# Folded gate weights and bias kept on chip, with a new order of work, in an 8-core decoder layer

## What was changed

- The fold's result no longer goes through DRAM. ScalarE writes the high part of wg straight from PSUM, VectorE the low part (PSUM minus high part); wg, the bias row bg and the small tables get SBUF of their own for the whole kernel. The steps whigh.wg and wlow.wg, the store and the load are gone.
- The bias is folded as a row that stands on all 128 partitions: bv is spread to 128 columns and is the stationary side of 4 products with 328 columns, in place of 12 products with one column each, a store and a broadcast load.
- Each piece of the fold's two inputs is one DMA in place of two; slope and core constants are one DMA in place of two.
- The load of xT.4 waits for the fold and bias steps themselves, no longer for the copies out of PSUM.
- The order of every engine and of the DMA queue is new.

```diff
@@ ORDERS (heads of the lists; "..." where the rest of a list is left out)
     "PE": """
-        fold.0 fold.1 fold.2 fold.3 q.0.0 q.0.1 scores.0.0 ctxv.0 pT.0.0 scores.1.0 pv.0.0 ctxv.1 pT.1.0 aT.0 av.0
-        pv.1.0 q.1.0 q.1.1 ctxk.0 aT.1 foldb ctxk.1 ctxk.2 ctxk.3 av.1 scores.2.0 scores.2.1 scores.3.0 scores.3.1
-        pT.2.0 q.2.0 pT.2.1 q.2.1 pT.3.0 pT.3.1 pv.2.0 pv.2.1 scores.4.0 pv.3.0 pv.3.1 scores.4.1 aT.2 scores.4.2
...
+        fold.0 fold.1 fold.2 fold.3 q.0.0 q.0.1 ctxv.0 ctxk.0 scores.0.0 ctxk.1 ctxk.2 ctxk.3 scores.1.0
+        pT.0.0 ctxv.1 pv.0.0 foldb q.1.0 aT.0 pT.1.0 q.1.1 pv.1.0 scores.2.0 scores.2.1 scores.3.0 av.0
+        scores.3.1 aT.1 q.2.0 q.2.1 pT.2.0 pT.2.1 av.1 pT.3.0 pT.3.1 scores.4.0 pv.2.0 pv.2.1 scores.4.1
...
     "ACT": """
-        folded.0 folded.1 xT.0 whigh.wqk.0 whigh.wqk.1 xT.1 whigh.wqk.2 whigh.wqk.3 q.0.0 q.0.1 exps.0 xr.0 pT.0.0
-        exps.1 whigh.wva.0 whigh.wva.1 whigh.wva.2 whigh.wva.3 pT.1.0 aT.0 xr.1 xT.2 xT.3 q.1.0 q.1.1 ctxk.0 aT.1 xr.2
-        ctxk.1 ctxk.2 xr.3 ctxk.3 xT.4 exps.2 xT.5 xT.6 exps.3 pT.2.0 xT.7 q.2.0 pT.2.1 q.2.1 xr.4 xr.5 pT.3.0 pT.3.1
...
+        xT.0 xT.1 whigh.wqk.0 whigh.wqk.1 whigh.wqk.2 whigh.wqk.3 q.0.0 q.0.1 folded.0 folded.1 xT.2 ctxk.0
+        ctxk.1 exps.0 xr.0 ctxk.2 xT.3 xr.1 ctxk.3 pT.0.0 exps.1 pT.1.0 q.1.0 xT.4 whigh.wva.0 aT.0 q.1.1
+        whigh.wva.1 xr.2 whigh.wva.2 whigh.wva.3 xT.5 xT.6 xr.3 xT.7 exps.2 exps.3 q.2.0 aT.1 xr.4 q.2.1
...
     "DVE": """
-        xT.0 wlow.wqk.0 wlow.wqk.1 xT.1 wlow.wqk.2 wlow.wqk.3 q.0.0 q.0.1 scores.0.0 ctxv.0 pT.0.0 scores.1.0 att.0
-        wlow.wva.0 wlow.wva.1 wlow.wva.2 wlow.wva.3 ctxv.1 pT.1.0 aT.0 xT.2 out.0 xT.3 att.1 x1.0 q.1.0 mask q.1.1
...
+        xT.0 xT.1 wlow.wqk.0 wlow.wqk.1 wlow.wqk.2 wlow.wqk.3 q.0.0 q.0.1 folded.0 folded.1 ctxv.0 scores.0.0
+        scores.1.0 bv xT.2 pT.0.0 mask ctxv.1 xT.3 att.0 foldb pT.1.0 q.1.0 q.1.1 wlow.wva.0 wlow.wva.1
...
     "SP": """
-        load.small load.fold.0 load.fold.1 load.fold.2 load.fold.3 load.xT.0 load.wqk.0 load.xT.1 load.wqk.1 load.ctx
-        load.ctxv load.xr.0 load.wva.0 load.res.0 load.xr.1 load.xT.2 load.xT.3 load.res.1 load.ctxk load.rows
-        load.xr.2 load.xr.3 store.fold load.xT.4 load.xT.5 load.xT.6 load.xT.7 load.xr.5 load.xr.4 store.x1.1
...
+        load.fold.0 load.xT.0 load.fold.3 load.fold.1 load.fold.2 load.xT.1 load.wqk.0 load.wqk.1 load.small
+        load.ctx load.ctxv load.ctxk load.xT.2 load.xT.3 load.res.0 load.xr.0 load.xr.1 load.rows load.xr.2
+        load.res.1 load.wva.0 load.xT.4 load.xT.5 load.xT.6 load.xr.3 load.xr.5 load.xT.7 load.xr.4 load.res.2
...
@@ load of xT.4
                         sp.wait_ge(kT_kept, C)
                         sp.wait_ge(vm_kept, 2)
-                        sp.wait_ge(fold_kept, 2)
-                        sp.wait_ge(fold_b_kept, 1)
+                        sp.wait_ge(fold_full, C)
+                        sp.wait_ge(bg_ready, 1)
@@ the store (SyncE) is gone
-                elif name == "store" and what == "fold":
-                    sp.wait_ge(fold_kept, 2)
-                    sp.dma_start(folded_d.rearrange("(c p) n -> p c n", p=P), folded[:]).then_inc(fold_stored, 16)
...
@@ one load for each piece of the fold
-                    sp.dma_start(fold_wg[:, d, :], a["gate_wT"][rows, :]).then_inc(fold_in[d], 16)
-                    sp.dma_start(fold_wv[:, d, :], a["ffn_wv"][rows, :]).then_inc(fold_in[d], 16)
+                    sp.dma_start(fold_in[:, d, :], a["gate_wT_wv"][rows, :]).then_inc(fold_loaded[d], 16)
@@ TensorE, foldb
-                    for j in range(GB):
-                        cols = slice(j * P, min(GW, (j + 1) * P))
-                        for d in range(C):
-                            last = pe.matmul(out[0:cols.stop - cols.start, j:j + 1], fold_wg[:, d, cols], fold_bv[:, d:d + 1],
-                                             start=(d == 0), stop=(d == C - 1))
+                    for d in range(C):
+                        last = pe.matmul(out[:, 0:GW], bv_wide[:, d, :], fold_wg[:, d, :], start=(d == 0), stop=(d == C - 1))
@@ TensorE, first scores step
                     if count(*key) == 1:
-                        pe.wait_ge(fold_kept, 2)
+                        pe.wait_ge(wg_lo, 2)
@@ ScalarE, folded
-                    act.activation(folded[:, banks, :], scores[:, banks, 0:GW], ACT.Copy).then_inc(fold_kept, 1)
+                    act.activation(wg[0][:, banks, :], scores[:, banks, 0:GW], ACT.Copy).then_inc(wg_hi, 1)
@@ VectorE
+                elif name == "folded":
+                    banks = slice(2 * at[0], 2 * at[0] + 2)
+                    dve.wait_ge(wg_hi, at[0] + 1)
+                    dve.tensor_tensor(wg[1][:, banks, :], scores[:, banks, 0:GW], wg[0][:, banks, :].bitcast(F32),
+                                      ALU.subtract).then_inc(wg_lo, 1)
+                elif name == "bv":
+                    dve.wait_ge(bv_in, 16)
+                    dve.tensor_copy(bv_wide[:], fold_bv[:].unsqueeze(2).broadcast_to([P, C, P])).then_inc(bv_spread, 1)
```

More of the change, by code:

```diff
@@ new lines @@
+        pT.0.0 ctxv.1 pv.0.0 foldb q.1.0 aT.0 pT.1.0 q.1.1 pv.1.0 scores.2.0 scores.2.1 scores.3.0 av.0
+        scores.3.1 aT.1 q.2.0 q.2.1 pT.2.0 pT.2.1 av.1 pT.3.0 pT.3.1 scores.4.0 pv.2.0 pv.2.1 scores.4.1
+        pv.3.0 scores.4.2 scores.5.0 scores.5.1 aT.2 pv.3.1 av.2 scores.5.2 aT.3 q.3.0 q.3.1 pT.4.0 pT.4.1
+        av.3 scores.6.0 scores.6.1 scores.6.2 pv.4.0 pT.4.2 pT.5.0 pv.4.1 scores.6.3 pT.5.1 pT.5.2 pv.4.2
+        pv.5.0 scores.7.0 scores.7.1 scores.7.2 scores.7.3 aT.4 pv.5.1 pT.6.0 pv.5.2 pT.6.1 av.4 pT.6.2 pv.6.0
@@ new lines @@
+        pv.6.1 pT.6.3 x1T.0.0 pv.6.2 aT.5 x1T.0.1 pv.6.3 av.5 pT.7.0 xq.0.0 pT.7.1 pT.7.2 pv.7.0 xs.0.0.0
+        xs.0.0.1 pv.7.1 pT.7.3 xs.0.1.0 aT.6 pv.7.2 pv.7.3 av.6 aT.7 xq.0.1 x1T.1.0 x1T.1.1 av.7 xpT.0.0.0
+        xs.0.1.1 xpT.0.0.1 xpT.0.1.0 xs.0.2.0 ends.0.0 xs.0.2.1 xq.1.0 xpT.0.1.1 xpv.0.0 xpT.0.2.0 xs.0.3.0
+        ends.0.1 ends.0.2 xs.0.3.1 xpT.0.2.1 xpv.0.1 xs.1.0.0 xpT.0.3.0 xs.1.0.1 xpv.0.2 xpT.0.3.1 xs.1.1.0
+        xs.1.1.1 ends.0.3 xpT.1.0.0 xq.1.1 ends.1.0 xpT.1.0.1 xpv.0.3 xpT.1.1.0 xs.1.2.0 xs.1.2.1 xpv.1.0
@@ new lines @@
+        xpT.1.1.1 xs.1.3.0 xs.1.3.1 xpT.1.2.0 wo.0.0 ends.1.1 wo.0.1 ends.1.2 xpT.1.2.1 xpv.1.1 xpT.1.3.0
+        xpT.1.3.1 xpv.1.2 ends.1.3 x1T.2.0 x1T.2.1 xpv.1.3 x2T.0.0 xq.2.0 gate.0.0 xs.2.0.0 xs.2.0.1 x2T.0.1
+        wo.1.0 xs.2.1.0 wo.1.1 xpT.2.0.0 xs.2.1.1 xq.2.1 xpT.2.0.1 x1T.3.0 gate.0.1 ends.2.0 x1T.3.1 xs.2.2.0
+        xs.2.2.1 xpT.2.1.0 xpT.2.1.1 xpv.2.0 xq.3.0 xq.3.1 ends.2.1 ends.2.2 xs.2.3.0 xpT.2.2.0 xpT.2.2.1
+        xs.2.3.1 xs.3.0.0 x2T.1.0 x2T.1.1 xs.3.0.1 xpv.2.1 xpv.2.2 xpT.2.3.0 xpT.2.3.1 xs.3.1.0 ends.2.3
@@ new lines @@
+        gate.1.0 gate.1.1 xpT.3.0.0 xpT.3.0.1 xs.3.1.1 xpv.2.3 xpT.3.1.0 hT.0.0 xs.3.2.0 xs.3.2.1 hT.0.1
+        yv.0.0 yw.0.0 ends.3.0 xs.3.3.0 xs.3.3.1 xpv.3.0 xpT.3.1.1 xpT.3.2.0 wo.2.0 xpT.3.2.1 ends.3.1 wo.2.1
+        ends.3.2 hT.1.0 xpv.3.1 yv.0.1 xpT.3.3.0 xpT.3.3.1 yw.0.1 ends.3.3 xpv.3.2 x2T.2.0 x2T.2.1 xpv.3.3
+        yv.1.0 yw.1.0 wo.3.0 gate.2.0 gate.2.1 hT.1.1 x2T.3.0 wo.3.1 yv.1.1 yw.1.1 x2T.3.1 gate.3.0 gate.3.1
+        yv.2.0 hT.2.0 hT.2.1 yv.2.1 yw.2.0 yw.2.1 yv.3.0 hT.3.0 hT.3.1 yv.3.1 yw.3.0 yw.3.1
@@ L152 @@
[L152 to L161, removed]
@@ new lines @@
+        pT.2.0 pT.2.1 pT.3.0 xr.5 exps.4 pT.3.1 aT.2 aT.3 q.3.0 q.3.1 pT.4.0 pT.4.1 exps.5 pT.4.2 pT.5.0
+        exps.6 pT.5.1 pT.5.2 aT.4 xr.6 pT.6.0 whigh.wq.0 whigh.wq.1 whigh.wq.2 whigh.wq.3 xr.7 pT.6.1 pT.6.2
+        pT.6.3 x1T.0.0 aT.5 x1T.0.1 exps.7 keys pT.7.0 xq.0.0 pT.7.1 pT.7.2 xe.0.0.0 xe.0.0.1 aT.6 pT.7.3 aT.7
+        xq.0.1 x1T.1.0 x1T.1.1 xe.0.1.0 xpT.0.0.0 xpT.0.0.1 xpT.0.1.0 xe.0.1.1 xe.0.2.0 ends.0.0 xe.0.2.1
+        xq.1.0 xpT.0.1.1 xpT.0.2.0 oT.0.0 ends.0.1 ends.0.2 xe.0.3.0 xpT.0.2.1 xe.0.3.1 xpT.0.3.0 oT.0.1
@@ new lines @@
+        xe.1.0.0 xpT.0.3.1 xe.1.0.1 xpT.1.0.0 ends.0.3 xe.1.1.0 xq.1.1 ends.1.0 oT.0.2 xpT.1.0.1 xe.1.1.1
+        xpT.1.1.0 oT.0.3 xe.1.2.0 xe.1.2.1 xpT.1.1.1 xpT.1.2.0 oT.1.0 xe.1.3.0 xe.1.3.1 ends.1.1 ends.1.2
+        xpT.1.2.1 x2.0.0 oT.1.1 xpT.1.3.0 xpT.1.3.1 ends.1.3 x1T.2.0 x1T.2.1 oT.1.2 x2T.0.0 x2.0.1 oT.1.3
+        xq.2.0 xe.2.0.0 xe.2.0.1 xe.2.1.0 x2T.0.1 xpT.2.0.0 xq.2.1 xpT.2.0.1 x1T.3.0 xe.2.1.1 x1T.3.1 ends.2.0
+        xpT.2.1.0 xpT.2.1.1 xe.2.2.0 xe.2.2.1 oT.2.0 tanh.0 x2.1.0 xq.3.0 x2.1.1 ends.2.1 ends.2.2 xq.3.1
@@ new lines @@
+        xpT.2.2.0 xpT.2.2.1 xe.2.3.0 x2T.1.0 x2T.1.1 gate_exp.0 xe.2.3.1 oT.2.1 xpT.2.3.0 xpT.2.3.1 xe.3.0.0
+        xe.3.0.1 oT.2.2 ends.2.3 xe.3.1.0 xpT.3.0.0 xpT.3.0.1 hT.0.0 xpT.3.1.0 oT.2.3 hT.0.1 xe.3.1.1 xe.3.2.0
+        xe.3.2.1 ends.3.0 tanh.1 ye.0.0 xpT.3.1.1 gate_exp.1 xpT.3.2.0 oT.3.0 ends.3.1 xpT.3.2.1 xe.3.3.0
+        hT.1.0 ends.3.2 xe.3.3.1 x2.2.0 xpT.3.3.0 xpT.3.3.1 x2.2.1 ends.3.3 oT.3.1 ye.0.1 x2T.2.0 x2T.2.1
+        oT.3.2 oT.3.3 ye.1.0 x2.3.0 tanh.2 x2T.3.0 hT.1.1 x2.3.1 gate_exp.2 ye.1.1 x2T.3.1 tanh.3 hT.2.0
@@ L165 @@
```

(71 more changed lines are left out.)

112 lines of the change are left out of this document (29 added, 83 removed).

## The computation

```python
scores = einsum('bqe,bke->bqk', x @ W_qk, x) * SCALE + (kpos - qpos) * slope   # causal
x = layernorm(x + softmax(scores) @ (x @ W_v.T))
x = layernorm(x + cross_attention(x, ctx, mask) @ Wo.T)          # 16 heads of 32
V = x @ Wv.T + bv                                                # feed-forward part
r = V @ Wg.T + bg                                                # 8 gate scores
pv = einsum('epd,nd->nep', Wp, V)                                # 8 x 8 prototypes
c = sqrt(sum(pv * pv, -1)) / sqrt(P)
s = ln(r, g_r, b_r) + sigmoid(alpha) * ln(c, g_c, b_c)
w, sel = softmax of the top 2 of s
delta = sum over experts e: w_e * (silu(V @ W1[e].T + b1[e]) @ W2[e].T + b2[e])
x = layernorm(x + V + delta)
```

## The kernel as it stood

| what | value |
|---|---|
| time, median of 3 runs | 405.58 us (405.2 to 405.89) |
| span of the profiled execution, slowest core (core 7) | 418.1 us |
| span of core 0 in the same execution | 403.6 us, clock 0.968 |
| median of cores 0 to 3 | 402.7 us, clock 0.968 |
| median of cores 4 to 7 | 417.8 us, clock 0.906 |
| core 7: busy TensorE / VectorE / ScalarE / GpSimd | 384.3 / 218.5 / 173.4 / 124.8 us |
| core 7: DMA moved | 28.95 MB |

### Profiler output for the unedited kernel

How to read it: one execution, slowest core, us unless ns; L and a number is a source line. 1 busy time by engine, 2 the same in 40 slices (tenths; PEclk the granted TensorE clock), 3 DMA queues, 4 the chain that set the end, 5 groups by cost and what they waited for, 6 DMA issues and landing times.

```text
span 418.1 us, 6414 instructions; the slowest of 8 cores (402.2 to 418.1 us)
## 1 busy us (share of the span) xinstructions
PE 384.3 (92%) x2120; PEld 322.6 (77%) x2120; DVE 218.5 (52%) x743; ACT 173.4 (41%) x468; POOL 124.8 (30%) x210
## 2 busy tenths in 40 slices
PE   3678899959999999999999999899999999999894
PEld 2476489839888988888888997586999878778673
DVE  0142751325322333233663667998578889546863
ACT  1322602125212131212731768876396885722211
POOL 8302212200400050001300334765253465425531
PEclk9969777876888888888999999999999999999999
DMA  6999100058000140010600039000110000010001
GB/s 165 306 304 292 55 0 3 2 152 274 1 2 0 52 151 0 2 37 15 201 26 2 25 108 273 7 27 26 27 27 0 2 4 24 4 50 0 27 25 75
DMA packets 20095, 28.95 MB, mean 69 GB/s; under 512 B 2528, under 2 KB 9952, under 8 KB 20064
## 3 DMA queue, kind: packets, MB, share of 16 engines
...
## 4 chain that ended last, share of the span: by engine, by line
PE 84%; DVE 5%; DMA 5%; issue 2%; ACT 2%; SPq 0%; POOLq 0%; POOL 0%; DVEq 0%; ACTq 0%
PE mmp L42 16%; PE mmp L44 16%; PE mmp L43 16%; PE scores L42 6%; PE scores L44 5%; PE scores L43 5%; PE trp L745 5%; DMA xT_whole<-xT_pairs_in 4%; PE trp L882 3%; PE scores L775 3%; PE mmp L905 2%; PE mmp L903 2%; PE mmp L767 2%; PE trp L892 1%; PE mmp L758 1%
## 5 line engine op out<-in xcount | busy, mean ns | idle before, releaser
L1026 ACT ACTIVATE xprobs<-xprobs,shift 128x154 f32<-128x154 f32 x128 | 52.4, 413 | 20.3 <-DVE shift L1237 20.3
L631 POOL TENSOR_TENSOR xr_lo<-xr_whole,xr_hi 128x1024 fp32r<-128x1024 f32 x8 | 18.9, 2376 | 74.4 <-ACT xr_hi L987 74.4
L1234 DVE CUSTOM_DVE_ANT_0 xprobs<-scores,mask_row 128x154 f32<-128x154 f32 x128 | 33.0, 313 | 5.0 <-ACT xpT L1034 2.9
L42 PE MATMUL scores<-xT_hi,qT_lo 128*128 128x512 f32 (+1 forms) x80 | 33.2, 414 | 1.5 <-issue 1.5
L1166 DVE CUSTOM_DVE_ANT_0 probs<-scores,alibi 128x512 f32<-128x512 f32 (+1 forms) x20 | 12.7, 637 | 38.9 <-PE scores L44 38.9
L44 PE MATMUL scores<-xT_hi,qT_hi 128*128 128x512 f32 (+1 forms) x80 | 32.5, 407 | 0.0
L43 PE MATMUL scores<-xT_lo,qT_hi 128*128 128x512 f32 (+1 forms) x80 | 32.5, 406 | 0.0
L42 PE MATMUL mmp<-xr_hi,pT_lo 128*128 128x512 f32 x72 | 30.7, 427 | 0.0
L44 PE MATMUL mmp<-xr_hi,pT_hi 128*128 128x512 f32 x72 | 29.9, 416 | 0.0
L43 PE MATMUL mmp<-xr_lo,pT_hi 128*128 128x512 f32 x72 | 29.9, 415 | 0.0
L42 PE MATMUL mmp<-xT_hi,wqk_lo 128*128 128x256 f32 x64 | 21.1, 330 | 7.3 <-DVE xT_lo L1144 6.0
...
## 6 DMA issues: line engine op xcount, KB each, us to landing
...
```

Source lines behind the costliest of these rows:

```text
L42: pe.matmul(out, ll, rh, start=start, stop=False, skip_group_check=skip)
L631: pool.tensor_tensor(low[:], raw[:], high[:].bitcast(F32), ALU.subtract).then_inc(xr_lo, 1)
L1026: act.activation(head, head, ACT.Exp, bias=shift[:, n % RING, r:r + 1], scale=float(DH) ** -0.5, accum_out=row_sum[:, n % RING, r:r + 1]). ...
L1234: dve.tensor_tensor_reduce(xprobs[n % RING][:, r, :], scores[:, 2 * (n % 2) + r // 2, col:col + CTX], mask_row[:], 1.0, CUT, ALU.add, ALU. ...
```

## A guess before measuring

The prediction took TensorE as the bound, with its idle time and granted clock able to move. Its terms summed as 405.6 - 14 + 2 = 393.6 us, range 388.5 to 400.

## On the chip

The edit saved 5.3% of the run time.

The kernel takes 384.6 us (383.49 to 385.07, 4 runs), against 405.74 us for the kernel before on the same chip: a ratio of 0.9468 with a 95% interval of 0.9439 to 0.9496, 21 us off. The forecast was 393.6 us, with a range from 388.5 to 400.

What follows compares the result with a forecast made beforehand.

Steps and rivals of the forecast that it cites:

- the two stalls: TensorE's 6.0 us wait for xT_lo before the first q step, and its idle time in 74 to 94 us behind xT.4.
- The copies of the folded weights hold the first q step: After the last fold matmul, ScalarE's two folded copies precede the xT and wqk splits; splits first takes 5 us off.
- one launch less: Ahead of the fold loads: one launch-time DMA less takes 1 us off.
- strongest way to the other side: In-order queues: moved-back loads hold TensorE 8 us early, another stall replaces the second, later orders cost 7 us; about 407.5 us.
- The load of xT.4 is late: Second stall: the load waits for kept context keys until about 73 us; coming some 25 us earlier takes 7 us off.
- The DRAM round trip of the folded weights holds up nothing: Later stages: losing the DRAM round trip and one weight split changes nothing, 0 us.
- The clock gives 1 us: Second stall, 74 to 94 us, TensorE at a clock of 0.85: 1 us off for the clock.
- The later stages give 0: Later stages lose a DRAM round trip and one weight split, which hold up nothing there: 0 us.
- small new waits cost 2 us: Re-ordered queues bring small new waits; with wg's new low part ahead of the first scores they cost 2 us.

## Review

### Why the kernel got faster, and by more than forecast

The forecast was 393.6 us, 12 us less than before, and 21 us came off. The direction was right and the two stalls were the right ones; the measured time is outside the range of 388.5 to 400 us.

**Main cause.** The kernel before stored the folded bias to DRAM as 384 pieces of 4 bytes, 1.5 KB in all, in the same queue as everything else, right ahead of the load of xT.4. On core 0 this store took 17.0 us to land, and from 72 to 83 us the DMA engines were 5% busy while loads of 2 MB stood behind it. xT.4 was there 16.5 us after its issue, TensorE stood 6.6 us, and then ran at a granted clock of 0.50 for some 8 us. With this store alone left out (the bias row is then loaded from an input, without the part that comes from bv) and all else as before, the kernel took 393.8 us in place of 404.95 us: 11 of the 21 us. The whole new data path (folded weights and bias kept on chip, merged loads, the bias as a row) in the old order of work took 391.6 us, and the new order brought the last 7 us.

The steps of the forecast, one by one:

- *The copies of the folded weights hold the first q step; moved back they give 5 us, and one launch less another 1 us.* Nearly right in size for the start of that step: it went from 24.86 to 20.14 us on core 0, 4.7 us. But it isn't a gain of 5 us by itself: with only these two copies moved the kernel gained about 3 us, and its first scores step waited 2.0 us for them. The forecast's strongest way to the other side had a fold load put behind that of xT.0 hold TensorE; it did, for 3.3 us, paid out of the earlier start. (The price of that way doesn't add up as written: 8, 7 and 7 us on top of 393.6 us make 415.6 us, not 407.5 us.)
- *The load of xT.4 is late because the context keys and the bias product are late, and the new order brings it forward; 7 us.* **This step failed as a cause.** The load was issued at 71.9 us, and TensorE had work until 83.8 us. With the bias store left out it was issued as late, at 70.4 us, and its data was there 4.9 us later; after the whole change it took 5.88 us. The late issue would thus have done no harm; the 16.5 us to landing did it, and the small store, for which the forecast had no term, made them. The chain of waits showed the long landing ahead of the forecast, and it was taken over without asking what it was spent on. The 6.6 us of the wait did go, near the 7 us forecast, but they go in the old order too once the store is left out: the size was right by luck.
- *The DRAM round trip of the folded weights holds up nothing: 0.* Right for the weights, wrong for the bias. The small bias store, part of the same round trip, was worth 11 us. From the kernel without it to the whole data path in the old order core 0 gained 2.4 us, and 1.8 us of these lie in the context-key products right behind the bias products: they took 5.07 us behind 12 products of one column each, with a clock of 0.79 in 66 to 72 us, and 3.31 us behind the 4 products with 328 columns that replace them, with a clock of 1.00. The forecast had no term for this new shape. It was not tried by itself; with only the two copies moved, three of eight cores had no slow stretch there although the bias products had one column. The 656 KB store and load and the splitting of wg have at most 0.6 us left.
- *The clock gives 1 us.* **This term was mis-sized, and it is the largest part of the miss.** On core 0 the forecast's terms come to 11 us of idle time (5 + 7 + 1 - 2) and 1 us of clock; measured are 15.0 us of idle time and 6.8 us of busy time, with nearly the same instructions. With the bias store alone left out, counted from the bias products on, busy time fell by 3.1 us and idle time by 7.9 us: the idle stretch was paid in part a second time, in the slow one behind it. With the wait of 6.6 us kept but filled with extra products that nobody uses, the clock behind it was 1.00 in place of 0.50 and the later steps came 2.3 us sooner, 0.5 us of it by chance. The Trainium skill says in "TensorE: Matmul & The Clock Gate", section "What's actually happening", that the default state is the throttled one and that activity releases it. The trace agrees, with 0.50 behind 6.6 us of idle time and 1.00 behind the same time filled.
- *The later stages give 0, and small new waits cost 2 us.* Off by some 6 us in the good direction. From the data path in the old order to the full change, core 0 fell from 388.4 to 381.8 us: 5.1 us less idle time and 1.5 us less busy time. Some 3 us of it are there by the last q step (121.6 to 118.7 us) and belong to the early stages; the other 4 us, against a forecast cost of 2, come later (282.3 to 274.6 us at the last transposed x1). In that later part the wait of the scores for a shift fell from 2.2 to 1.1 us and the clock of 0.70 in 240 to 245 us behind it is gone. Which steps of the new order do this was not tried one by one.

What stays open: the share of the order by itself, without the new path, and what the small store does in the time until it has landed. On core 0 its 384 pieces have all gone through the DMA engines between 67 and 69 us, and it lands at 83.9 us; on cores 1 and 2 it landed at 75 us and xT.4 was as late all the same. The run without the store left it out on all cores at once, so it doesn't tell a core's own store from its neighbours'. The Trainium skill says in "DMA: Bandwidth & Descriptors", section "Specifications", that below 512 bytes the DMA engine does a read-modify-write, and in "Queues, rings and completion order" that each DMA engine takes its descriptors in the order of the ring. The trace agrees with the second in so far as the first packets of the load come behind those of the store, at 73 us; no run here shows the first, or separates the size of the pieces from their number.
